# The second bias of the expert layers: a matmul over 128 rows in place of one over 2 rows

### What does this kernel compute?

```python
# x: (2, 1024, 128); E = 8 experts, K = 2, DIM = 128, HID = 512
logits = xf @ gate_w + gate_b
top_w, top_i = jax.lax.top_k(logits, K)
gw = jax.nn.softmax(top_w, axis=-1).astype(xf.dtype)
combine = (gw[:, :, None] * jax.nn.one_hot(top_i, E, dtype=xf.dtype)).sum(axis=1)
out = jnp.zeros_like(xf)
for e in range(E):
    h = jax.nn.gelu(xf @ w1[e] + b1[e], approximate=False)
    out = out + combine[:, e:e + 1] * (h @ w2[e] + b2[e])
shared = jax.nn.gelu(xf @ ws1 + bs1, approximate=False) @ ws2 + bs2
return (out + shared).reshape(orig_shape)

# the whole
x = x + attn_a(layernorm(x)); x = x + ffn(layernorm(x))
x = x + attn_b(layernorm(x)); x = x + ffn(layernorm(x))
```

### What was edited?

The bias tile is widened from 2 to all 128 partitions. VectorE zeroes it once, after the last expert weights have been split, and writes the two bias rows into it. The bias matmul then takes all 128 rows of the ones and of the bias tile; 126 of them add zero.

```diff
-        fb2s = stage[0:2, 0, :].bitcast(F16)[:, 0:NE * D]
+        fb2s = stage[:, 0, :].bitcast(F16)[:, 0:NE * D]
...
                     offset = fb2s[:, ex * D:ex * D + D] if isinstance(ex, int) else fb2s[:, bass.ds(ex * D, D)]
-                    last = nc.tensor.matmul(o, ones16[0:2, :], offset, start=False, stop=True)
+                    last = nc.tensor.matmul(o, ones16[:], offset, start=False, stop=True)
...
             nc.vector.tensor_scalar(fb2h, fb2h, ident[0:2, 1:2], None, ALU.mult).then_inc(small_hi, 1)
-            e.wait_ge(small_hi, 3)
-            nc.vector.scalar_tensor_tensor(out=fb2s, in0=fb2, scalar=WS, in1=fb2h, op0=ALU.mult, op1=ALU.subtract)\
+            e.wait_ge(w_lo, 2 * NE)
+            nc.vector.memset(fb2s, 0.0).then_inc(small_hi, 1)
+            e.wait_ge(small_hi, 4)
+            nc.vector.scalar_tensor_tensor(out=fb2s[0:2], in0=fb2, scalar=WS, in1=fb2h, op0=ALU.mult, op1=ALU.subtract)\
                 .then_inc(small_lo, 1)
```

### What does the profiler show before the change?

How to read it: one execution, slowest core, us unless ns; L and a number is a source line. 1 busy time by engine, 2 the same in 40 slices (tenths; PEclk the granted TensorE clock), 3 DMA queues, 4 the chain that set the end, 5 groups by cost and what they waited for, 6 DMA issues and landing times.

```text
span 1993.3 us, 38374 instructions
## 1 busy us (share of the span) xinstructions
PE 1887.6 (95%) x12032; PEld 844.6 (42%) x12032; DVE 1439.5 (72%) x3214; ACT 1239.3 (62%) x2010; POOL 1093.5 (55%) x460
## 2 busy tenths in 40 slices
PE   4799999999999987999988999999999999889999
PEld 1233333333333334666643333333333333356666
DVE  7466676676676888888875767766766766588886
ACT  5677666677667656444466676666776666544445
POOL 0577787877787781000005877888878888700000
PEclk7899999999999998999988999999999999989999
DMA  4111211111211211000001112211112111000000
GB/s 138 32 33 34 62 32 32 32 32 33 62 32 33 53 54 55 2 0 0 0 22 43 33 33 49 46 32 32 32 32 61 34 32 33 1 1 1 0 0 22
DMA packets 36357, 64.04 MB, mean 32 GB/s; under 512 B 6072, under 2 KB 17720, under 8 KB 36290
## 3 DMA queue, kind: packets, MB, share of 16 engines
q1 hardware_dynamic: 36290, 63.19, 13.5%
HBM read 11.66 MB, written 1.05 MB: 6 GB/s over the span
## 4 chain that ended last, share of the span: by engine, by line
PE 87%; DVE 6%; ACT 4%; issue 2%; DMA 0%; SPq 0%; POOL 0%; DVEq 0%; ACTq 0%; POOLq 0%
PE ps L558 23%; PE ps L486 12%; PE ps L487 10%; PE ps L515 7%; PE ps L1090 4%; PE ps L1091 3%; PE ps L1092 3%; PE ps L1072 3%; PE ps L574 3%; PE ps L1074 3%; PE ps L1073 3%; PE ps L567 3%; PE ps L1095 2%; PE ps L533 1%; PE ps L535 1%
## 5 line engine op out<-in xcount | busy, mean ns | idle before, releaser
L898 POOL TENSOR_TENSOR acc<-acc,pt 128x1024 f32<-128x1024 f32 x384 | 934.4, 2433 | 249.8 <-ACT pt L657 233.1
L657 ACT ACTIVATE pt<-ps 128x512 f32<-128x512 f32 x1024 | 530.1, 607 | 311.2 <-PE ps L487 306.5
L558 PE MATMUL ps<-pt,vb 128*64 128x512 f32 x2048 | 499.4, 608 | 6.2 <-ACT pt L657 6.2
L486 PE MATMUL ps<-heads 128*128 128x512 f16 x1024 | 393.9, 385 | 7.9 <-DVE mxp L840 6.7
L487 PE MATMUL ps<-heads 67*128 67x512 f16 (+1 forms) x1024 | 391.2, 382 | 0.0
L840 DVE CUSTOM_DVE_ANT_0 mabs<-ps,mabs 128x512 f16<-128x512 f32 x512 | 332.6, 686 | 69.2 <-ACT mabs L665 69.2
L1151 ACT ACTIVATE pt<-ps,now_b 128x512 f32<-128x512 f32 x288 | 189.5, 691 | 216.3 <-PE ps L1074 216.3
L665 ACT ACTIVATE mabs<-ps 128x1024 f16<-128x1024 f32 x256 | 264.8, 1034 | 64.7 <-PE ps L515 54.7
L861 DVE RECIPROCAL att<-ps 128x128 f32<-128x128 f32 x256 | 225.5, 923 | 31.1 <-PE ps L567 27.5
L486 PEld LDWEIGHTS ps<-heads 128*128 128x128 f16 x1024 | 100.4, 98 | 336.6 <-issue 150.2
L558 PEld LDWEIGHTS ps<-pt,vb 128*64 128x64 f32 x2048 | 124.6, 136 | 253.2 <-issue 179.8
(11 more groups left out here) (145 smaller groups left out, 2476.5 us busy)
## 6 DMA issues: line engine op xcount, KB each, us to landing
heads<-pair SPq DMA_DIRECT2D x160, 256.0 KB, 4.7
heads<-qh SPq DMA_DIRECT2D x32, 256.0 KB, 4.7
stage<-in_fw SPq DMA_DIRECT2D x16, 256.0 KB, 3.5
heads<-mrow SPq DMA_DIRECT2D x128, 1.0 KB
x<-in_x SPq DMA_DIRECT2D x4, 256.0 KB, 3.1
acc<-in_wa SPq DMA_DIRECT2D x2, 512.0 KB, 5.8
acc<-in_wb SPq DMA_DIRECT2D x2, 512.0 KB, 3.9
out<-x SPq DMA_DIRECT2D x4, 256.0 KB, 2.3
```

Of the source, the lines that this page charges most:

```text
L486: nc.tensor.matmul(o, hb[:, h, KA, keys], hb[:, h, QA, queries], start=True, stop=False)
L558: last = nc.tensor.matmul(ps[HD * h:HD * h + HD, 4, :], vb[b][:, kt, HD * h:HD * h + HD], pt[:, u % 4, h, :], start=(kt == 0), stop=(kt == ...
L657: nc.scalar.activation(pt[:, u % 4, h, :], ps[:, 2 * (u % 2) + h, :], ACT.Exp, scale=self.scale).then_inc(self.probs, 1)
L898: nc.gpsimd.tensor_tensor(acc[:, c], one, pt[:, u % 4], ALU.add).then_inc(self.summed, 1)
```

### What were the times without the change?

| what | value |
|---|---|
| time, median of 3 (lowest to highest) | 1997.06 us (1992.84 to 1999.53) |
| profiled execution: time, span | 1995.36 us, 1993.3 us |
| mean granted TensorE clock | 0.973 |
| TensorE matmul busy | 1887.6 us (95%), 12032 matmuls |
| TensorE weight load busy | 844.6 us (42%) |
| VectorE busy | 1439.5 us (72%) |
| ScalarE busy | 1239.3 us (62%) |
| GpSimd busy | 1093.5 us (55%) |
| chain that ended last | TensorE 87%, VectorE 6%, ScalarE 4% |

### What was expected?

The prediction took TensorE to bound the two expert stages, with VectorE close behind. Gain 57 us, less 4 us for waiting and 1 us for zeroing, made 52 us, so 1945 us, between 1936 and 1958.

### Did it help?

Change in run time: -2.4%.

| | before | after |
|---|---|---|
| time, median (lowest to highest) | 1994.95 us (1991.05 to 1999.53) | 1947.52 us (1945.94 to 1948.26) |
| profiled execution: time, span | 1995.36, 1993.3 us | 1947.13, 1945.0 us |
| TensorE matmul busy | 1887.6 us (95%) | 1832.3 us (94%) |
| TensorE weight load busy | 844.6 us | 837.3 us |
| VectorE busy | 1439.5 us (72%) | 1434.0 us (74%) |

The ratio of the times is 0.9761, with a 95% interval from 0.9743 to 0.9779: the kernel became 2.4% faster, by some 47 us. (The median of before has one run more in it here than in the table ahead of the prediction. The experiments have thirteen runs of before beside them, with a median of 1997.24 us; their ratios are taken to those.)

What follows compares the result with a forecast made beforehand.

Steps and rivals of the forecast that it cites:

- weights that are not loaded under the running matmul: Around each 2-row bias matmul: going from 128 rows to 2 and back keeps the next weights from loading early, 0.20 us.
- looks to the array like its neighbours: Second-layer matmuls: over 128 rows the bias matmul resembles those around it, so both steps fall to 0.056 us.
- TensorE paces the expert stages: Both expert stages: TensorE is busy for all of a 40 us stretch mid-first-stage, while VectorE works 34.04 us.
- Each bias matmul loses 0.20 us to two pauses, and over 128 rows both go: Steps around 288 bias matmuls: 0.31 us per pair in place of 0.11, a gain of up to 57 us.
- VectorE comes close but does not take over in the loop: Expert stages: the 40 us stretch shrinks to 35 us, of which VectorE needs 34; TensorE still leads, narrowly.
- Stretches in which TensorE waits anyway take 4 us off the gain, as it will wait longer where the gating falls: Chunks with the gating: TensorE already idles 2.3 of 20 us and will wait longer there; 4 us taken off.
- The zeroing costs 1 us: VectorE, ahead of the experts: zeroing costs at most the 1.35 us of its same-width neighbour; taken as 1 us.
- The way in which it could have failed: Bias matmuls: pauses come from changing operand, steps stay 0.15 us, zeroing is added, 1998 us; chances 0.05 same, 0.02 slower.

### Why was the prediction right, and where it was off?

**The main cause.** The kernel became faster because its 288 bias matmuls no longer have fewer rows than their neighbours. A matmul over 2 rows between matmuls over 128 rows cost 0.31 us in the two steps before and behind it, in place of 0.11: at each change the load of the next weights began 0.15 us behind the start of the matmul in front (850.73 behind 850.58, and 850.88 behind 850.73), where it begins together with it among equals (both at 850.52). All of them stood on TensorE, which sets the pace of most of the two expert stages. With 65 rows the kernel took 1948.0 us and with 64 rows 1996.44 us, against 1947.52 us with 128 rows and 1997.24 us with 2. The border lies between 64 and 65 rows, and on either side of it the number of rows makes no difference that was measured. With the 2 rows kept and two bias matmuls placed side by side, half as many changes cost half as much: 1972.34 us. That the pauses go with the change of rows is shown by these runs; what TensorE does during a pause is not.

By the distances between starts, a change between 128 rows and 64 or 2 costs 0.10 us on each side (0.15 and 0.16 us in place of 0.056), and a change between 128 and 65 rows nothing (0.06 and 0.05 us).

The prediction read the pauses as weights that are not loaded under the running matmul. The traces show a load that begins late, and no more: the record of the matmul in front runs from 850.58 to 850.80, and the load of the ones begins at 850.73, before that end. And that the bias matmul "looks to the array like its neighbours" over 128 rows is shown as far as the times go: its load begins at 850.08, within 0.01 us of the start of the matmul in front (850.07 in the kernel after).

**TensorE paces the expert stages.** Right for the two loops over six experts, 96 bias matmuls in each. In the first one TensorE was busy for all of 151.9 us before and all of 132.4 us after. In the stretches ahead of the loops, where the gating lies, and behind them it was right for a part only, as told below.

**Each bias matmul loses 0.20 us to two pauses, and over 128 rows both go.** Right. The loop's 96 bias matmuls saved 19.5 us, or 0.203 us each, and the steps around them fell to 0.05 and 0.06 us.

**VectorE comes close but does not take over in the loop.** Right, and narrow: it was to need 34 of 35 us, and it needs 128.24 of 132.4 us, which is 97%. Before, it waited for the down part in 52 of the 72 chunks; after, in 4. The waits of VectorE's add for the bias matmul, summed over those that the trace names (first before, then after: us, times):

```profile
  DVE x L1252: 38.1, 52
```

```profile
  DVE x L1252: 4.8, 4
```

**Stretches in which TensorE waits anyway take 4 us off the gain, as it will wait longer where the gating falls.** This term was too small: they took 9. And the wait that was named for it didn't grow. Outside the two loops lie the other 96 bias matmuls: some 16 in each stage's opening with the gating, and 32 in its end. At the loop's rate they would have saved 19.5 us, and they saved 1.3 us in the first opening, 0.3 in the second, 3.0 in the first end and 6.0 in the second, 10.6 us together.

*The openings.* VectorE works on the gating there between two splits, and the down part waits for the split, as the chain of waits of the first stage's opening shows after the change (start, us, what):

```profile
814.07 0.30 DVE att L1181
815.62 2.28 DVE ix L1190 x17
...
821.75 0.70 DVE heads L1237
822.60 0.27 PE ps L1090
```

TensorE was idle for 3.36 us at the end of this chain, and for as long before the change: the gating starts when TensorE has made its inputs, so it came earlier along with them, 12.7 us into the stage in place of 14.4 us. What grew is the wait for another split, in front of the gating. TensorE's waits for VectorE's splits in the openings (us in all, times, longest), of the first stage before and after, then of the second before and after:

```profile
PE ps L1090 <- DVE heads L1237: 3.4, 1, 3.4
PE ps L1090 <- DVE heads L1237: 3.9, 2, 3.4
```

```profile
PE ps L1090 <- DVE heads L1237: 3.9, 2, 3.4
PE ps L1090 <- DVE heads L1237: 6.2, 2, 3.4
```

The wait in front of the gating grew from nothing to 0.5 us in the first stage and from 0.5 to 2.8 us in the second, where VectorE also finishes the normalization ahead of the experts. With 65 rows these two waits were 0.5 and 1.9 us, and the one behind the gating again 3.4 us.

The clock of TensorE also had a part. The down part behind the gating has the same 52 matmuls everywhere; its windows (length, then busy us of TensorE, weight loads, VectorE, ScalarE, GpSimd, then granted clock) in the first and in the second stage, before and then after:

```profile
822.30:827.46 5.16, 5.16 (x52) 4.19 (x53) 4.76 (x12) 0.28 (x1) 0.00 (x0) 0.67 0.00 0
1783.12:1789.46 6.34, 6.34 (x52) 5.14 (x53) 4.76 (x12) 0.28 (x1) 0.00 (x0) 0.52 0.00 0
```

```profile
822.60:828.09 5.49, 5.49 (x52) 5.49 (x53) 4.75 (x12) 0.27 (x1) 0.00 (x0) 0.50 0.00 0
1760.98:1766.48 5.50, 5.50 (x53) 5.50 (x54) 4.76 (x12) 0.27 (x1) 0.00 (x0) 0.50 0.00 0
```

After the change all of it ran at a granted clock of 0.50, so in the first stage four bias matmuls without pauses took 0.3 us more than four with them. This isn't put down to the change: behind the same wait the part with 64 rows had clocks of 0.67 and 1.00 in the two stages, and with 65 rows 0.50 and 0.66. What sets the clock there isn't shown by these runs.

*The end of the first stage.* It saved 3.0 us and the end of the second 6.0 us with the same matmuls. Two waits of TensorE for a split account for most of the difference (in brackets the idle time):

```profile
969.29 0.23 PE L1090 MATMUL ps<-w2h,heads 128*128 x1 [1.00 <-DVE heads L1237]
1002.75 0.27 PE L1090 MATMUL ps<-w2h,heads 128*128 128x128 f16 x1 [2.47 <-DVE heads L1237]
```

The first is new. Ahead of it VectorE splits the weights of the second attention, as the chain of waits names, and at 97% in the loop it had no slack left to hide this work:

```profile
961.70 0.93 issue
962.63 2.35 DVE wl L707 x2
968.55 0.70 DVE heads L1237
```

The second was 0.82 us before, and it is 0.85 us in the end of the second stage. It goes back to ScalarE, which takes the square root of the next normalization between the GELUs of the last two chunks and loads its tables twice for it, as its timeline shows:

```profile
994.34 1.28 ACT L202 ACT_TABLE_LOAD   x1
995.63 0.20 ACT L202 ACTIVATE std<-var 128x4 f32<-128x4 f32 x1
995.85 1.28 ACT L1149 ACT_TABLE_LOAD   x1
```

Before, ScalarE waited 1.5 and 1.6 us for TensorE ahead of the two chunks in front, so it had time to spare for most of these 2.8 us; after, it was busy for 9.94 of the 10 us from 990 to 1000. Behind this wait the last down part ran with a granted clock of 0.65 and took 4.35 us in place of 3.61, and this isn't put down to the change either: with 65 rows the clock stayed at 1.00 behind a wait of 2.45 us. These causes are read from the traces, and no run took them out one by one.

**The zeroing costs 1 us.** It took 0.54 us on VectorE, and of the 2.0 us by which the first stage began later, 1.8 us were there long ahead of it. So no more than 0.2 us can be put down to the zeroing.

**The sum.** 57 - 4 - 1 = 52 us and 1945 us were forecast, 47 us and 1947.52 us measured, or 50 us against the 1997.24 us of the later runs of before. The size of the pauses was right. The step that missed is the 4 us for waiting: the openings and the ends took 9. The zeroing cost next to nothing in place of 1 us, which makes up for a little of that.

**The way in which it could have failed**, pauses that come from the change of operand and not from the rows, is ruled out: the operands are the same buffers with 2, 64, 65 and 128 rows, and the time went from 1996.44 to 1948.0 us between 64 and 65.

### What carries over to other kernels?

A small matmul among large ones is judged by the distance between starts on both sides of it, and not by its duration or its rows: here 2 rows and 128 rows both showed 0.22 us, and the 2 rows cost 0.20 us more. Where such a matmul must stand among matmuls over 128 rows, it can be filled with zeros beyond 64 rows (here 1948.0 us with 65 rows, 1996.44 us with 64), or several of them can be put side by side so that they share the change (here 1972.34 us with pairs, in place of 1997.24 us). Before counting the gain, see which engine is next: here VectorE went from 85% to 97% of the loop, and work that had been hidden on it and on ScalarE came to the surface where the stages end.

### What did the runs show of the hardware that wasn't expected?

- The border is sharp, which the prediction left open: 65 rows cost nothing and 64 rows all of it (1948.0 and 1996.44 us), and 64 rows pause as long as 2 (0.15 and 0.16 us).
- The rows hardly matter for the load of the weights itself: by the median record of line 1095, a load of 2 rows of 128 columns took 90 ns, one of 64 rows 92 ns, and one of 65 or 128 rows 98 ns.
- The clock behind a wait differs between stretches with the same matmuls and the same idle time. Behind 3.4 us without work, the down part with bias matmuls over 64 rows took 5.17 us at a granted clock of 0.67 in the first stage and 3.73 us at 1.00 in the second. A gain or a loss of this size in one such stretch says nothing of a change.
